# A selective-scan block on one core: decays in a ring of three PSUM banks, and ten state indices weighed by GpSimd

## The chip, the cores and the metric

The kernel runs on one core of a Trainium2 chip. The metric is the device time of one execution in microseconds (us); smaller is better. A core has five engines that are programmed separately and meet at semaphores: PE (TensorE, matrix products), DVE (VectorE), ACT (ScalarE), POOL (GpSimd) and SP (SyncE, which here only issues transfers).

## What is computed

The input is `x` (4 x 256 x 256) and a context (4 x 256 x 128). A state-space block takes the context, and a feed-forward layer with quantised weights follows. What matters here is the middle:

```
x_in  = in_proj_w @ context            # 256 channels
u     = silu(causal conv of x_in, 4 taps)
B, C  = x_proj_w @ u                   # 16 state indices each
delta = softplus(dt_proj_w @ ... + b)
for t in 0..255:                       # per batch, channel, state index n
    state[n] = state[n] * exp(delta_t * A[n]) + delta_t * u_t * B_t[n]
    y_t      = sum over n of state[n] * C_t[n]
y = (y + D * u) * silu(layernorm(x))
x = x + y;   x = x + ffn(layernorm(x)) # gate, value and output products, rounded to integers
```

## The kernel before

The four batches are two groups (g = 0, 1) of two batches; 256 channels are two halves of 128 partitions. One unit of the recurrence is one state index of one half, 128 partitions x 512 time steps (two batches). With 16 state indices, two halves and two groups there are 64 units, i = 0 to 63. The running state index is m = i // 2, from 0 to 31; m = 16 is where group 1 begins. A unit goes through these steps:

- **drive(m)**, POOL, L493 (L491 for m = 0): delta * u * B for both halves at once. B comes through a transfer, `b_wide`. Four drives can be in flight: drive(m) waits until both scans of m - 4 are done.
- **decay(i)**, ACT, L655: exp(delta * A) into a ring of ND buffers. Decay i waits until scan i - ND is done. In the kernel before ND is 5: buffers 0, 2 and 4 are PSUM banks (`decay`), buffers 1 and 3 lie in SBUF (`decay_sb`).
- **scan(i)**, DVE, L900: the recurrence over 512 steps as one instruction, from the decay and the drive, into a state buffer.
- **weighing**: state * C. For most indices DVE does it (L910), one unit at a time, with C broadcast over the partitions in a PSUM bank by PE (**spread(m)**, L1179, into `cwide`). For the indices in POOL_C, POOL does it (L503), both halves at once, from a second state buffer `pool_state` into `pool_wstate`, with C from a transfer, `c_wide`. On POOL the weighing of m stands right after drive(m + 3).
- **sum(i)**, PE, L1158: four 128x128 transposes add the weighed state into `ysum`. A unit weighed by DVE is summed at PE's step i + 2, one weighed by POOL at step 2m + 6.

DVE runs scan(0), scan(1), weighing of 0, scan(2), weighing of 1 and so on, without a weighing where POOL has it. Every engine's order is written out by hand: the lists at the top of the file say after which unit i an engine does a piece of the other work. DVE does the layer norm of x (`normalise`, L827) at i = 1 to 8, the splitting of C for group 1 (`split_c(1)`, from L867) at 14, the last steps of delta for group 1 (`deltas_rest`, L890 and L891) at 27, the gate of group 0 (`gate_and_add(0)`, L923) at 33, the FFN's input of group 0 at 37, and its values from 46 on. ACT does the silu of group 1's channels, two gates and the projection, with two table loads, after decay 14 (`ACT_U`, `ACT_PROJ`); the softplus parts of group 1 after decays 16 and 18; and the gate functions of the FFN after decays 44, 47, 56 and 58, with table loads behind 47 and 58. PE turns the quantised weights over (`PE_ROWS`, steps 21 to 31), and ACT reads them out of two work banks (`ACT_ROWS`). In POOL's queue four steps of a softplus stand behind drives 10 to 13, and `add_x`, scale parts and a residual behind drives 18, 20 and 21.

A scan of an index weighed by POOL waits, before it overwrites `pool_state`, for the weighing that read it last: `last_of_rank(i, EH)` is the unit two places back among POOL's. SP issues `b_wide` (two indices at a time, three buffers) and `c_wide` (two buffers) in one queue, in order of m.

```
def decays(i): ...
    if i >= ND:
        act.wait_ge(s_scan, i - ND + 1)
def last_of_rank(i, k): ...                 # k-th unit back, of the same kind (DVE's or POOL's)
POOL_C = (17, 21, 24, 26, 28)
```

Of the kernel before, what the change touches and what calls it, by code (L numbers as in the profile page):

```python
# [25 lines left out]
P = 128  # L26
B, L, DM, DI = 4, 256, 128, 256
G, BG = 2, 2
EH, LB = DI // P, L // P
NS, DR, TAPS = 16, 8, 4  # L30
GT = BG * LB
W = BG * L
HID = 4 * DI
HT = HID // P
BANK = 512
# [3 lines left out]
FLOOR = 1e-5  # L39
QMAX = 127.0  # L40
NDR = 4
NDP, NDS = 3, 2
ND = NDP + NDS
NB = 2
NBB = 3
NST = 3
# [24 lines left out]
PE_VAL, DVE_VAL, DVE_VAL2 = (45, 48, 59, 60), (46, 48, 60, 62), (47, 49, 61, 62)  # L71
ACT_QUANT, PE_TURN, ACT_TURN = (52, 54, 65, 68), (49, 54, 65), (53, 61, 67)
PE_OUT, DVE_OUT = (50, 58, 67), (51, 60)
POOL_C = (17, 21, 24, 26, 28)
POOL_WAIT, SUM_WAIT = 3, 6
TURNS, WARM = (6, 6), (20, 3)

# [1 line left out]
def on_pool(i):  # L79

    return i // EH in POOL_C


def rank(i):

    return sum(on_pool(k) == on_pool(i) for k in range(i))
# [55 lines left out]
def block_program(nc, x, ctx, in_proj_w, conv_w, conv_b, x_proj_w, dt_proj_w, dt_proj_b, A_log, D,  # L142
# [3 lines left out]
    with stack:  # L146
        def sb(name, shape, dt=F32):
            return stack.enter_context(nc.sbuf_tensor(name, shape, dt))

        def pb(name, shape, dt=F32):  # L150
            return stack.enter_context(nc.psum_tensor(name, shape, dt))

        def sem(name):
# [42 lines left out]
        aneg = sb("aneg", [P, EH, NS])  # L196
        skip = sb("skip", [P, G, EH, W])
        drive = sb("drive", [P, NDR, EH, W])
        decay_sb = [sb(f"decay_sb{i}", [P, W]) for i in range(NDS)]
        state = sb("state", [P, NST, W])  # L200
        wstate = sb("wstate", [P, NWS, W])
        pool_state = sb("pool_state", [P, EH, W])
        pool_wstate = sb("pool_wstate", [P, EH, W])
        c_wide = sb("c_wide", [P, 2, W])

# [30 lines left out]


        work = [pb(f"work{i}", [P, BANK]) for i in range(2)]
        decay_ps = [pb(f"decay{i}", [P, BANK]) for i in range(NDP)]
        decay = [decay_ps[0], decay_sb[0], decay_ps[1], decay_sb[1], decay_ps[2]]  # L240
        cwide = pb("cwide", [P, BANK])
        ysum = pb("ysum", [P, GT, DI])

        yflat = ysum[:].rearrange("p t e -> p (t e)")
        banks = [work[0][:], work[1][:], yflat[:, 0:BANK], yflat[:, BANK:2 * BANK],
                 *(d[:] for d in decay_ps), cwide[:]]
        bc_rows = nc.dram_tensor("bc_rows", (G * 2 * NS, W), F32, kind="Internal").ap()
        bias_split = nc.dram_tensor("bias_split", (2, PARTS, HID), BF16, kind="Internal").ap()

# [62 lines left out]
        def wait_weighed(eng, i):  # L312

            if on_pool(i):
                eng.wait_ge(s_poolw, rank(i) // EH + 1)
            else:
                eng.wait_ge(s_wst, rank(i) + 1)

        def wait_summed(eng, i):

            eng.wait_ge(s_ysum, SUMS.index(i) + 1)

        def last_of_rank(i, k):

            same = [n for n in range(i) if on_pool(n) == on_pool(i)]
            return same[-k] if len(same) >= k else None
# [13 lines left out]
        def _(sp):  # L340
# [41 lines left out]
            for g in range(G):  # L382
# [4 lines left out]
                for c in range(g * NS // NB, (g + 1) * NS // NB):  # L387
# [8 lines left out]
                    for m in range(c * NB, (c + 1) * NB):  # L396
                        if m in POOL_C:
                            k = POOL_C.index(m)
                            if k > 1:
# [11 lines left out]
        def _(pool):  # L411
# [84 lines left out]
            def weigh(m):  # L496

                k = POOL_C.index(m)
                pool.wait_ge(s_scan, EH * (m + 1))
                pool.wait_ge(s_cload[k % 2], 16 * (k // 2 + 1))  # L500
                if k:
                    wait_summed(pool, EH * POOL_C[k - 1] + EH - 1)
                nc.gpsimd.tensor_tensor(pool_wstate[:], pool_state[:], c_wide[:, k % 2].unsqueeze(1).to_broadcast([P, EH, W]),  # L503
                                        ALU.mult).then_inc(s_poolw, 1)

            def add_x(g):
# [47 lines left out]
            for g in range(G):  # L554
                for n in range(NS):
                    scan_drive(g * NS + n)
                    m = g * NS + n
                    if m - POOL_WAIT in POOL_C:
                        weigh(m - POOL_WAIT)
                    if m == POOL_SKIP:  # L560
                        skip_terms(1)
                    if m in POOL_SOFTPLUS:
                        softplus(POOL_SOFTPLUS.index(m))
                    if m == POOL_X1:
                        add_x(0)
                    if m == POOL_RSTD:
                        rstd(1)
                    if m == POOL_PARTS:
                        ffn_scale_parts(0, 0)
                    if m == POOL_X1B:  # L570
                        residual(0)
# [8 lines left out]
        def _(act):  # L580
# [62 lines left out]
            def decays(i):  # L643
# [5 lines left out]
                if i == 0:  # L649
                    act.wait_ge(s_forget, 1)  # L650
                if i >= ND:
                    act.wait_ge(s_scan, i - ND + 1)
                v = decay[i % ND][:].rearrange("p (b l) -> p b l", b=BG)
                d = delta[:, g, eh].rearrange("p (b l) -> p b l", b=BG)
# [152 lines left out]
        def _(dve):  # L807
# [22 lines left out]
            for t in decay:  # L830

                last = nc.vector.memset(t[:].rearrange("p (b l) -> p b l", b=BG)[:, :, 0:1], 0.0)
# [21 lines left out]
            for s in range(1, TAPS):  # L854
                dve.wait_ge(s_conv, s)
                last = nc.vector.scalar_tensor_tensor(v[:, :, s:], t[:, :, :L - s],
                                                      convw[:, 1, TAPS - 1 - s:TAPS - s], v[:, :, s:],
                                                      ALU.mult, ALU.add)
# [34 lines left out]
            def scan(i):  # L893
                dve.wait_ge(s_decay, i + 1)
                dve.wait_ge(s_drive, i + 1 if i < EH else i // EH + 2)
                last = last_of_rank(i, EH if on_pool(i) else NST)
                if last is not None:
                    wait_weighed(dve, last)
                dst = pool_state[:, i % EH] if on_pool(i) else state[:, rank(i) % NST]
                nc.vector.tensor_tensor_scan(dst, decay[i % ND][:], drive[:, i // EH % NDR, i % EH], 0.0,  # L900
                                             ALU.mult, ALU.add).then_inc(s_scan, 1)

# [98 lines left out]
            deltas(0, 1)  # L1001
            for i in range(G * UNITS):
                scan(i)
                if i and not on_pool(i - 1):
                    weigh(i - 1)
# [392 lines left out]
```

## Time and profile before

| what | value |
|---|---|
| time, median of 2 runs (range) | 240.57 us (238.10 to 243.03) |
| the profiled execution | 240.15 us |
| its span, first to last instruction | 238.0 us |
| mean granted TensorE clock | 0.76 |

The profiled execution is 2.15 us longer than its span, and lies 0.42 us below the median. A timeline row gives the start in us from the first instruction, the duration in us, the engine, the line, the operation with the tile written and the tiles read, their shapes and types, how many instructions the row merges, and in brackets the idle time ahead of it with what ended it. Starts are closer together than durations say: an engine begins the next instruction some 0.08 us before the last one is counted as ended.

### The profile page before, as it was taken

How to read it: one execution, taken by the hardware profiler on the slowest of the kernel's cores; microseconds unless marked ns; L12 is line 12 of the kernel's file. 1: busy time of each engine (PE TensorE's matmuls, PEld its weight loads, DVE VectorE, ACT ScalarE, POOL GpSimd, SP SyncE). 2: the span in 40 equal slices, each digit the busy share in tenths (PEclk: the TensorE clock that was granted, in tenths of full speed). 3: DMA queues.
4: the chain of work that ended last, by engine and by line, in shares of the span. 5: the costliest groups of instructions: out<-in, count | busy, mean ns of one | idle time of the engine just before them, and what ended most of it. 6: DMA issues, size and time to landing. Idle time of an engine off the chain costs nothing. (4 is left out here: it accounts for less than half of the span.)

```text
span 238.0 us, 2422 instructions
## 1 busy us (share of the span) xinstructions
PE 156.2 (66%) x711; PEld 98.3 (41%) x711; DVE 208.6 (88%) x296; ACT 129.3 (54%) x197; POOL 138.2 (58%) x127
## 2 busy tenths in 40 slices
PE   7981175583983573755700984954956768899984
PEld 6430132342732362644700650721555257444452
DVE  3889999999899999999999999999639997949671
ACT  2577781224699652277313699245935021666773
POOL 5045697444746999094895999997076201483000
PEclk9995559596785575699765796598575965999998
DMA  5985722202110410402021020305000000000001
GB/s 142 267 272 176 271 96 88 91 0 88 59 42 0 134 62 26 136 0 88 0 88 44 15 76 0 132 1 156 0 3 0 22 0 0 0 26 0 22 23 66
DMA packets 11970, 16.13 MB, mean 68 GB/s; under 512 B 3388, under 2 KB 8932, under 8 KB 11958
## 3 DMA queue, kind: packets, MB, share of 16 engines
q1 hardware_dynamic: 11958, 15.99, 20.7%
q8 instruction: 5, 0.08, 0.2%
q14 instruction: 7, 0.06, 0.1%
HBM read 14.80 MB, written 1.19 MB: 67 GB/s over the span
## 5 line engine op out<-in xcount | busy, mean ns | idle before, releaser
L493 POOL TENSOR_TENSOR drive<-du,b_wide 128x1024 f32<-128x1024 f32 x31 | 80.4, 2608 | 20.0 <-DVE state L900 14.1
L1158 PE MATMUL ysum<-ident,wstate 128*128 128x128 f32 x216 | 43.0, 351 | 7.0 <-DVE wstate L910 7.0
L1179 PE MATMUL cwide<-cparts,sel 128*128 128x512 bf16 x27 | 13.5, 501 | 48.0 <-DVE wstate L910 46.4
L1158 PEld LDWEIGHTS ysum<-ident,wstate 128*128 128x128 f32 x216 | 36.0, 186 | 14.7 <-DVE wstate L910 8.7
L900 DVE TENSOR_TENSOR_SCAN state<-decay_sb,drive 128x512 f32<-128x512 f32 x22 | 39.8, 1811 | 0.2 <-issue 0.2
L910 DVE TENSOR_TENSOR wstate<-state,cwide 128x512 f32<-128x512 f32 x54 | 35.5, 659 | 3.5 <-issue 2.0
L900 DVE TENSOR_TENSOR_SCAN state<-decay,drive 128x512 f32<-128x512 f32 x32 | 38.5, 1209 | 0.0
L655 ACT ACTIVATE decay<-delta,aneg 128x510 f32<-128x510 f32 x38 | 25.5, 683 | 11.9 <-DVE state L900 10.6
L655 ACT ACTIVATE decay_sb<-delta,aneg 128x510 f32<-128x510 f32 x26 | 18.6, 716 | 20.3 <-DVE state L900 13.0
L1179 PEld LDWEIGHTS cwide<-cparts,sel 128*128 128x128 bf16 x27 | 2.8, 105 | 58.3 <-DVE wstate L910 54.5
L1244 PE MATMUL work<-ternary,qT 128*128 128x512 bf16 x46 | 16.1, 440 | 6.4 <-DVE wtap L993 3.7
L503 POOL TENSOR_TENSOR pool_wstate<-pool_state,c_wide 128x1024 f32<-128x1024 f32 x5 | 12.7, 2547 | 9.5 <-PE ysum L1158 9.2
L718 ACT ACTIVATE wstage<-wstage,gam 128x512 f32<-128x512 f32 x16 | 10.7, 715 | 11.4 <-DVE gam L986 11.4
L1069 PE MATMUL work<-ident,wstage 128*128 128x128 f32 x80 | 14.2, 331 | 1.1 <-DVE wstage L978 1.1
L511 POOL TENSOR_TENSOR xhat<-xhat,x_in 128x1024 f32<-128x1024 f32 (+1 forms) x2 | 3.6, 1818 | 19.0 <-DVE xhat L928 15.4
L679 ACT ACTIVATE ternary<-work 128x512 bf16<-128x512 f32 x12 | 6.7, 595 | 13.0 <-PE work L1069 13.0
L1069 PEld LDWEIGHTS work<-ident,wstage 128*128 128x128 f32 x80 | 12.1, 176 | 2.0 <-DVE wstage L978 1.6
L900 DVE TENSOR_TENSOR_SCAN pool_state<-decay_sb,drive 128x512 f32<-128x512 f32 x4 | 9.6, 2400 | 3.6 <-POOL pool_wstate L503 3.6
L978 DVE SCALAR_TENSOR_TENSOR wstage<-work,gam,wstage 128x512 f32<-128x512 f32 x12 | 8.6, 741 | 3.4 <-ACT wstage L705 3.4
L724 ACT ACTIVATE gT<-work 128x512 bf16<-128x512 f32 x8 | 4.6, 594 | 12.2 <-PE work L1069 12.2
L1121 PE MATMUL work<-ctxT,wtapT 128*128 128x512 f32 x16 | 10.9, 786 | 0.0
L1158 PE MATMUL ysum<-ident,skip 128*128 128x128 f32 x16 | 3.8, 420 | 10.8 <-issue 8.7
(184 smaller groups left out, 328.8 us busy)
## 6 DMA issues: line engine op xcount, KB each, us to landing
b_wide<-bc_rows SPq DMA_DIRECT2D x16, 512.0 KB, 3.6
c_wide<-bc_rows SPq DMA_DIRECT2D x5, 256.0 KB, 3.6
x_in<-in_x SPq DMA_DIRECT2D x2, 512.0 KB, 4.7
wstage<-in_L_ffn_gate_w SPq DMA_DIRECT2D x1, 1024.0 KB, 8.1
wstage<-in_L_ffn_val_w SPq DMA_DIRECT2D x1, 1024.0 KB, 10.5
wstage<-in_L_ffn_out_w SPq DMA_DIRECT2D x1, 1024.0 KB, 8.3
ctx_in<-in_ctx SPq DMA_DIRECT2D x2, 256.0 KB, 4.2
out<-wtap SPq DMA_DIRECT2D x4, 128.0 KB, 1.7
```

The costliest lines, as they stand in the source:

```text
L493: nc.gpsimd.tensor_tensor(drive[:, m % NDR], du[:, m // NS], rows.unsqueeze(1).to_broadcast([P, EH, W]), ALU.mult).then_inc(s_drive, 1)
L503: nc.gpsimd.tensor_tensor(pool_wstate[:], pool_state[:], c_wide[:, k % 2].unsqueeze(1).to_broadcast([P, EH, W]), ALU.mult).then_inc(s_pool ...
L655: nc.scalar.activation(v[:, :, 1:L], d[:, :, 1:L], ACT.Exp, scale=aneg[:, eh, n:n + 1]).then_inc(s_decay, 1)
L718: nc.scalar.activation(v, v, ACT.Copy, bias=MAGIC, scale=gam[:, 6, t:t + 1]).then_inc(s_gq, 1)
L900: nc.vector.tensor_tensor_scan(dst, decay[i % ND][:], drive[:, i // EH % NDR, i % EH], 0.0, ALU.mult, ALU.add).then_inc(s_scan, 1)
L910: nc.vector.tensor_tensor(wstate[:, rank(i) % NWS], state[:, rank(i) % NST], cwide[:], ALU.mult).then_inc(s_wst, 1)
L978: release(nc.vector.scalar_tensor_tensor(v, bank[:], gam[:, 3, t:t + 1], v, ALU.mult, ALU.mult), name)
L1069: return nc.tensor.matmul(dst, lhsT=src, rhs=ident[0:src.shape[0], 0:src.shape[0]], start=True, stop=True, is_transpose=True, **flags)
L1121: last = nc.tensor.matmul(t[:], lhsT=wtapT[:, k, eh], rhs=ctxT[:, g, :, k:k + L], start=k == 0, stop=k == TAPS - 1)
L1158: last = nc.tensor.matmul(ysum[:, k, eh * P:(eh + 1) * P], lhsT=src[:, k * P:(k + 1) * P], rhs=ident[:], start=start and k % LB == 0, stop ...
L1179: nc.tensor.matmul(cwide[:], lhsT=sel[:, m % NS], rhs=cparts[:, m // NS], start=True, stop=True).then_inc(s_cwide, 1)
L1244: nc.tensor.matmul(bank[:], lhsT=qT[:, d, t * P:(t + 1) * P], rhs=wT[:, d, cols], start=d == 0, stop=False)
```

## The change

The two decay buffers in SBUF go, so that the ring has three buffers, all PSUM banks. POOL weighs ten state indices instead of five: 2, 5, 8, 13 and 19 are added. `pool_state` gets two buffers of both halves, so that a scan for POOL waits for the weighing before the last one. `pool_wstate` keeps one buffer. Nothing else moves: all lists of places stay.

```diff
-NDP, NDS = 3, 2
-ND = NDP + NDS
+ND = 3
+NPS = 2
...
-POOL_C = (17, 21, 24, 26, 28)
+POOL_C = (2, 5, 8, 13, 17, 19, 21, 24, 26, 28)
...
-        decay_sb = [sb(f"decay_sb{i}", [P, W]) for i in range(NDS)]
...
-        pool_state = sb("pool_state", [P, EH, W])
+        pool_state = sb("pool_state", [P, NPS, EH, W])
...
-        decay_ps = [pb(f"decay{i}", [P, BANK]) for i in range(NDP)]
-        decay = [decay_ps[0], decay_sb[0], decay_ps[1], decay_sb[1], decay_ps[2]]
+        decay = [pb(f"decay{i}", [P, BANK]) for i in range(ND)]
...
-                 *(d[:] for d in decay_ps), cwide[:]]
+                 *(d[:] for d in decay), cwide[:]]
...
-                nc.gpsimd.tensor_tensor(pool_wstate[:], pool_state[:], c_wide[:, k % 2].unsqueeze(1).to_broadcast([P, EH, W]),
+                nc.gpsimd.tensor_tensor(pool_wstate[:], pool_state[:, k % NPS], c_wide[:, k % 2].unsqueeze(1).to_broadcast([P, EH, W]),
...
-                last = last_of_rank(i, EH if on_pool(i) else NST)
+                last = last_of_rank(i, EH * NPS if on_pool(i) else NST)
...
-                dst = pool_state[:, i % EH] if on_pool(i) else state[:, rank(i) % NST]
+                dst = pool_state[:, rank(i) // EH % NPS, i % EH] if on_pool(i) else state[:, rank(i) % NST]
```

## Rows read from the trace of the kernel before

**Rows 1.** The page, busy time of each engine

```profile
PE 156.2 (66%) x711; PEld 98.3 (41%) x711; DVE 208.6 (88%) x296; ACT 129.3 (54%) x197; POOL 138.2 (58%) x127
```

**Rows 2.** Table by windows, first and last of six, 40 to 160 us

```profile
40.00:60.00 20.00, 10.71 (x36) 6.30 (x37) 20.00 (x22) 6.78 (x10) 9.40 (x4) 0.72 0.15 53
...
140.00:160.00 20.00, 14.23 (x57) 7.48 (x56) 19.79 (x21) 11.90 (x16) 19.71 (x8) 0.74 0.12 39
```

The columns are the stretch, its length, the busy time (and count) of PE, PE's weight loads, DVE, ACT and POOL, the granted TensorE clock as a share of full speed, the share of the DMA engines and GB/s.

**Rows 3.** Groups by line and shape: busy us, mean ns, idle before

```profile
L493 POOL TENSOR_TENSOR drive<-du,b_wide 128x1024 f32<-128x1024 f32 x31 | 80.4, 2608 | 20.0 <-DVE state L900 14.1 <-DVE du L891 5.9
...
L900 DVE TENSOR_TENSOR_SCAN state<-decay_sb,drive 128x512 f32<-128x512 f32 x22 | 39.8, 1811 | 0.2 <-issue 0.2
L900 DVE TENSOR_TENSOR_SCAN state<-decay,drive 128x512 f32<-128x512 f32 x32 | 38.5, 1209 | 0.0
...
L910 DVE TENSOR_TENSOR wstate<-state,cwide 128x512 f32<-128x512 f32 x54 | 35.5, 659 | 3.5 <-issue 2.0 <-DVE state L900 1.5
...
L503 POOL TENSOR_TENSOR pool_wstate<-pool_state,c_wide 128x1024 f32<-128x1024 f32 x5 | 12.7, 2547 | 9.5 <-PE ysum L1158 9.2 <-DVE pool_state L900 0.3
...
L900 DVE TENSOR_TENSOR_SCAN pool_state<-decay_sb,drive 128x512 f32<-128x512 f32 x4 | 9.6, 2400 | 3.6 <-POOL pool_wstate L503 3.6
```

**Rows 4.** Timeline of DVE: scans 1 and 3; scan 22, a weighing, scan 23

```profile
29.11 2.85 DVE L900 TENSOR_TENSOR_SCAN state<-decay_sb,drive 128x512 f32<-128x512 f32 x1 [0.17 <-issue]
...
36.55 3.37 DVE L900 TENSOR_TENSOR_SCAN state<-decay_sb,drive 128x512 f32<-128x512 f32 x1
...
85.55 1.21 DVE L900 TENSOR_TENSOR_SCAN state<-decay,drive 128x512 f32<-128x512 f32 x1
86.69 0.66 DVE L910 TENSOR_TENSOR wstate<-state,cwide 128x512 f32<-128x512 f32 x1
87.27 3.34 DVE L900 TENSOR_TENSOR_SCAN state<-decay_sb,drive 128x512 f32<-128x512 f32 x1
```

**Rows 5.** Timeline of POOL, beside scan 23

```profile
87.16 2.36 POOL L471 TENSOR_TENSOR du<-pre,du 128x1024 f32<-128x1024 f32 x1
```

**Rows 6.** Timeline of DVE: one normalise

```profile
46.24 2.14 DVE L827 TENSOR_SCALAR xhat<-x_in,mv,nv 128x256 f32<-128x256 f32 x1
```

**Rows 7.** Timeline of ACT: decay 14

```profile
57.39 0.69 ACT L655 ACTIVATE decay<-delta,aneg 128x510 f32<-128x510 f32 x1 [1.31 <-DVE state L900]
```

**Rows 8.** Timeline of DVE: scan 11, weighing of 12

```profile
59.57 1.37 DVE L900 TENSOR_TENSOR_SCAN state<-decay_sb,drive 128x512 f32<-128x512 f32 x1
...
65.28 0.69 DVE L910 TENSOR_TENSOR wstate<-state,cwide 128x512 f32<-128x512 f32 x1 [0.75 <-DVE state L900]
```

**Rows 9.** Timeline of POOL: first softplus step; drives 14 and 15

```profile
73.23 1.84 POOL L463 TENSOR_SCALAR du<-mag 128x1024 f32<-128x1024 f32 x1 [5.22 <-ACT lnw L634]
...
89.48 5.59 POOL L493 TENSOR_TENSOR drive<-du,b_wide 128x1024 f32<-128x1024 f32 x2
```

**Rows 10.** Timeline of DVE: first instruction of deltas_rest, scan 28, gate_and_add(0)

```profile
98.36 1.21 DVE L890 TENSOR_TENSOR delta<-du,lnw 128x1024 f32<-128x1024 f32 x1
...
100.82 1.22 DVE L900 TENSOR_TENSOR_SCAN state<-decay_sb,drive 128x512 f32<-128x512 f32 x1
...
112.12 1.21 DVE L923 TENSOR_TENSOR xhat<-ysum,szT 128x1024 f32<-128x1024 f32 x1
```

**Rows 11.** Timeline of DVE: weighing of 40, scan 48

```profile
137.39 0.69 DVE L910 TENSOR_TENSOR wstate<-state,cwide 128x512 f32<-128x512 f32 x1 [0.78 <-DVE state L900]
...
153.73 2.26 DVE L900 TENSOR_TENSOR_SCAN pool_state<-decay_sb,drive 128x512 f32<-128x512 f32 x1
```

**Rows 12.** Timeline of POOL: drives 22 to 24

```profile
139.16 7.88 POOL L493 TENSOR_TENSOR drive<-du,b_wide 128x1024 f32<-128x1024 f32 x3
```

**Rows 13.** Timeline of DVE: weighing of 54, scan 56, scan 61

```profile
172.20 0.69 DVE L910 TENSOR_TENSOR wstate<-state,cwide 128x512 f32<-128x512 f32 x1 [1.97 <-issue]
176.48 3.25 DVE L900 TENSOR_TENSOR_SCAN pool_state<-decay_sb,drive 128x512 f32<-128x512 f32 x1 [3.59 <-POOL pool_wstate L503]
...
187.34 1.21 DVE L900 TENSOR_TENSOR_SCAN state<-decay_sb,drive 128x512 f32<-128x512 f32 x1
```

## The prediction

> **What bounds the kernel now.** First the page's busy times: DVE is busy 88% of the span, the other engines 41 to 66% [rows 1]. In the table by windows DVE's busy time is 19.0 to 20.0 of 20 us in each of the six windows from 40 to 160 us [rows 2], the lowest 19.02, so the scan stage, from scan 0 to about 199 us, is DVE's. What follows, about 39 us, is the FFN of group 1, which the change does not touch.
>
> Then the groups by line, kept apart by shape: the same scan takes 1.209 us with its decay in PSUM (32 times), 1.811 us with it in SBUF (22 times), and 2.400 us on average for the four into `pool_state` [rows 3]. The timeline tells why. Scan 22 (PSUM) takes 1.21 us; scan 23 (SBUF) starts at 87.27 and takes 3.34 [rows 4]. POOL began an instruction at 87.16 that lasted 2.36 [rows 5], to 89.52, and 89.52 + 1.1 is the end of scan 23. A scan that reads two SBUF operands waits for the POOL instruction that was there first; one that reads a PSUM operand does not, nor does a weighing, whose C lies in PSUM (0.659 on average). Other DVE work has it too: a normalise took 2.14 [rows 6].
>
> **The change part by part.**
>
> *Decays in PSUM.* Removed: 22 x (1.811 - 1.209) + 4 x (2.400 - 1.209) = 13.2 + 4.8 = 18.0 us of DVE [rows 3]. Undisturbed SBUF scans take 1.21 to 1.22 [rows 10, 13], the PSUM ones 1.21 [rows 3, 4], so nothing is charged for PSUM. By the Trainium skill (Perfetto Trace Analysis, Optimizing Scalar/DVE Operations) a DVE access to PSUM carries some 65 ns more overhead than one to SBUF; by that the sum would be smaller by 26 x 0.065 = 1.7 us, an estimate. The trace does not agree with it here, and the measurement decides.
>
> *Ten fewer weighings on DVE.* From start to start a weighing takes 0.58 (86.69 to 87.27 [rows 4]): 10 x 0.58 = 5.8 us.
>
> *Five more on POOL.* 2.36 each undisturbed (the same shape as rows 4; the means of 2.55 and 2.61 [rows 3] contain waits for DVE): 11.8 us, on an engine that is busy 138 of 238.
>
> *Two `pool_state` buffers.* Scan 56 waited 3.59 for the one buffer [rows 13]; now the weighing before the last is enough, which is long done.
>
> If DVE alone set the pace, this would be 18.0 + 5.8 + 3.6 = 27.4 us. It will not, because:
>
> *The ring has three buffers.* A decay waits for the scan three back instead of five. ACT loses a lead of two scans, 2 x 1.71 (scan and weighing, 85.55 to 87.27 [rows 4]) = 3.4 us, and each of ACT's longer pieces now stands in front of DVE. What is queued behind a waiting decay on ACT is that other work, and PE and POOL wait for it. So I carry DVE's clock through the stage, marker by marker; gains are against the old start.
>
> 1. *To scan 11.* Old start 59.57 [rows 8]. Off go 1.64 and 2.16 for scans 1 and 3 (to 1.21 [rows 4]), two weighings (4 and 5) for 1.16, and an estimated 0.85 because the normalises meet a POOL that runs ahead (0 to 1.7 are the ends, 1.7 being one collision less, 2.14 - 0.40). New start 53.8, end 55.0.
>
> 2. *ACT's block after decay 14.* Decay 14 began at 57.39, when scan 9 had ended [rows 7]. Now it needs scan 11: 55.0, a gain of only 2.4. Behind it stand two table loads, two silus, two gates and the projection; PE waits for these in order, and its spread(6) comes behind. The weighing of 12 started 65.28 - 57.39 = 7.89 after decay 14 [rows 7, 8]; PE is a little earlier with what stands ahead, so I take 7.6 (7.2 to 7.9): 62.6. DVE has only scans 12 and 13 in between and idles about 5.5 us. Gain there, and at split_c(1): 2.7, not 5.8.
>
> 3. *To scan 28.* The second softplus part stands after decay 18, which now needs scan 15, behind split_c(1). So POOL's softplus begins at 72.9, as good as before (73.23 [rows 9]). From there POOL has softplus 0, drive 11, weighing 8 (new), softplus 1, drive 12, softplus 2, drive 13, softplus 3: 1.84 + 1.95 for the two with a constant and 6 x 2.35: 17.9 us, to 90.8. DVE waits some 0.7 for drive 12 and 1.2 for drive 13. It reaches deltas_rest at about 91.4, while drives 14 and 15 run. Before, POOL was through with them at 95.07 (89.48 + 5.59) and deltas_rest came at 98.36, free of collisions [rows 9, 10]. Now its two instructions wait for one drive each: done at 97.7 instead of 100.82. Gain 3.1 (6.5 if nothing collided).
>
> 4. *To gate_and_add(0), 112.12 [rows 10].* Weighings 26 and 27 are gone, but PE and ACT must still pass the weight rows between them, where ACT's read after decay 31 now needs scan 28, and PE must add 32 sums. DVE could be there at 108.1; with PE at its slow clock the sums end at 112.7. I take 109.0, near the lower end, since PE's rows already ran fast from 100 us on. Gain 3.1 (-0.6 to 4.0).
>
> 5. *To the weighing of 40, 137.39 [rows 11].* The path there is normalise, scale parts on POOL, turns on PE, reads on ACT, spread(20). DVE already waited 0.78 for it; the weighings of 38 and 39 that go lie beside it. Gain stays 3.1.
>
> 6. *To scan 48, 153.73 [rows 11].* Here POOL sets drives: three ran in 7.88 from 139.16 [rows 12], and the weighing of m = 19 now stands between drives 22 and 23. Drive 22 ends 0.8 earlier without collisions, drive 23 only at 145.45 (old clock), and DVE waits 1.8 for it. ACT's block after decay 47 starts after scan 44 instead of 42 and holds the first value product another 1.2. The collisions of scans 43 and 46, 1.6 each, pay for that. Gain +0.5.
>
> 7. *To the weighing of 54, 172.20 [rows 13].* The collisions of 48 and 51 go, but decay 56 needs scan 53; PE gets ACT's reads of the gate so much later that spread(27), for which DVE waits 1.97 [rows 13], comes no earlier than before on the old clock. Gain of 6 and 7 together 0.2.
>
> 8. *To scan 61, 187.34 [rows 13].* Off go 3.59 and 3.25 - 1.21 = 2.04 at scan 56 and 0.4 at scan 58: 6.0. New waits take some 2.6 back: decay 59 behind ACT's last block, spread(29), drive 30, which stands behind the weighing of 26 on POOL, and the output product. Gain +3.4.
>
> From there to the end nothing changes. Sum: 3.1 + 0.2 + 3.4 = 6.7 us. The profiled execution took 240.15, so 233.45; the median of the runs lies 0.42 above it, so **234 us**, 2.7% below 240.57. About 2% (4.8 us, to 235.8) is what a measurement of this kernel can tell from no change. Step 4's ends (-3.7 to +0.9), step 3 (up to 3.4 more) and some 2 us each for the hand-carried waits of 6 to 8 make the forecast's own range 229 to 239.
>
> **The rivals.**
>
> *More is kept.* PE keeps its fast clock, deltas_rest finds gaps, ACT's blocks hide: only the 5.5 idle of step 2 and the 1.9 of step 3 are lost of 27.4: 240.15 - 20.0 + 0.4 = 220.5. For it: DVE is never idle for long before. Against: steps 2 and 3 set later marks absolutely, whatever DVE wins ahead of them.
>
> *No change: POOL's longer hold.* Each weighing moved gives DVE 0.58 and keeps POOL on SBUF for 2.36. DVE work that still collides (eight normalises before, four after, clips, deltas_rest) waits for it: 5 x 2.36 = 11.8 less the 3.5 counted in step 3 is 8.3 more, 241.8. For it: the 2.14 of [rows 6]. Against: most of the DVE time left is scans and weighings, which read PSUM. Beside it stands the Trainium skill (same page and section), which warns that offloading work between DVE and GpSimd might not help, as they share an SBUF read port; it goes with the collision of [rows 4, 5], and by that rule alone the time is this one.
>
> *Slower: the ring.* ACT enters seven pieces (after decays 14, 16, 18, 47, 53, 56, 58) two scans later. If what hangs on each is on DVE's path for the full 3.4, that is 23.8, and two POOL weighings ahead of drives that DVE waits for add 4.7: 28.5 against the 27.4 less the 3.6 that then reappears, 23.8. The time is 245.3; it decides from a mean of 2.7 us a piece on. For it: step 2, where the piece costs all of that. Against: several of these pieces waited for PE or DVE anyway.
>
> That the change does not do what it says (PSUM scans disturbed by ACT's write to the next bank) has against it 32 scans at 1.209 with ACT and POOL at work; no chance of its own.
>
> **How the numbers follow.** Forecast 0.55, more kept 0.12, no change 0.20, slower 0.13. Of the forecast's 229 to 239 some seven tenths lie below 235.8: faster 0.39 + 0.12 = 0.51; within 2%: 0.16 + 0.20 = 0.36; slower 0.13. The range reaches 1 us under 229, since that side has little left, and to 243 above, past the second rival: **228 to 243**.
>
> **What would show it.** All 64 scans at 1.2 us. DVE idle of 5 to 6 us ahead of the weighing of 12, and after it deltas_rest at 5 us or more for its two instructions. POOL without a gap from its first softplus step to drive 15. An idle DVE ahead of scan 46, and none of 3.6 ahead of scan 56. Wrong it would be if scans exceed 1.3 us, if the weighing of 12 has no long wait, or if DVE's busy time falls by under 15 us.

## The result and the profile after

The changed kernel takes 226.57 us (median of 11 runs, 224.53 to 230.91), the kernel before beside it 238.77 (10 runs, 238.01 to 243.03). The ratio is 0.9443 [0.9405, 0.948]: 5.6% faster, or 238.77 x 0.0557 = 13.3 us. It compares the faster runs of the two kernels, without four of after (228.6 us and more) and one of before that count as a slower state; the medians over all differ by 12.2. The forecast was 6.7 us, and the time lies below its range. The profiled execution after took 224.68 us with a span of 222.7, which is 1.9 below its median, while that of before lay 1.4 above; so the two traces differ by 15.3 us of span, 2 more than the ratio says.

The page of the kernel after: the engines' busy times, then two groups (busy us, mean ns, idle ahead). They answer to [rows 1] and to POOL's part of [rows 3].

```profile
PE 147.9 (66%) x706; PEld 91.6 (41%) x706; DVE 185.6 (83%) x284; ACT 129.2 (58%) x197; POOL 138.0 (62%) x132
...
L491 POOL TENSOR_TENSOR drive<-du,b_wide 128x1024 f32<-128x1024 f32 x31 | 74.4, 2417 | 3.0 <-DVE state L898 1.8
...
L501 POOL TENSOR_TENSOR pool_wstate<-pool_state,c_wide 128x1024 f32<-128x1024 f32 x10 | 23.6, 2363 | 9.8 <-PE ysum L1156 8.5
```

The groups of DVE in the kernel after, by line and shape, to be laid beside [rows 3]:

```profile
L898 DVE TENSOR_TENSOR_SCAN state<-decay,drive 128x512 f32<-128x512 f32 x44 | 52.4, 1208 | 1.0 <-issue 1.0
L908 DVE TENSOR_TENSOR wstate<-state,cwide 128x512 f32<-128x512 f32 x44 | 29.1, 663 | 11.4 <-issue 11.4
L898 DVE TENSOR_TENSOR_SCAN pool_state<-decay,drive 128x512 f32<-128x512 f32 x20 | 24.3, 1214 | 0.3 <-ACT decay L653 0.3
...
L825 DVE TENSOR_SCALAR xhat<-x_in,mv,nv 128x256 f32<-128x256 f32 x8 | 6.7, 838 | 0.0
...
L889 DVE TENSOR_TENSOR du<-delta,u 128x1024 f32<-128x1024 f32 x1 | 3.2, 3175 | 0.1
...
L888 DVE TENSOR_TENSOR delta<-du,lnw 128x1024 f32<-128x1024 f32 x1 | 2.8, 2775 | 0.0
```

All 64 scans take 1.2 us. DVE's busy time falls by 23.0 us. POOL does five weighings more, 23.6 us instead of 12.7, in no more time. A drive now takes 2417 ns instead of 2608, which gives 31 x 0.19 = 5.9 us back; the other half comes from shorter instructions of POOL's other work. And DVE now stands idle ahead of weighings for 11.4 us, which was 3.5. So in these two traces about two thirds of what DVE was relieved of became time (15.3 of 23.0).

Where it came from is seen stage by stage. Each stage begins at the start of the instruction named; "before" is worked out from [rows 7, 8, 10, 11, 13], "forecast" from the prediction's steps, "after" from the timeline of the kernel after, all in us.

| stage | before | forecast | after | gain beyond forecast |
|---|---|---|---|---|
| start to decay 14 | 57.39 | 55.0 | 51.34 | 3.7 |
| to weighing of 12 | 7.89 | 7.6 | 9.04 | -1.4 |
| to scan 28 | 35.54 | 35.1 | 33.01 | 2.1 |
| to gate_and_add(0) | 11.30 | 11.3 | 11.66 | -0.4 |
| to weighing of 40 | 25.27 | 25.3 | 24.15 | 1.1 |
| to scan 48 | 16.34 | 15.8 | 15.47 | 0.4 |
| to weighing of 54 | 18.47 | 18.8 | 18.63 | 0.1 |
| to scan 61 | 15.14 | 11.7 | 9.33 | 2.4 |
| to the end | 50.66 | 50.7 | 50.07 | 0.6 |

Three stages carry the miss: the first, the one to scan 28, and the one to scan 61. The timeline of DVE in the kernel after, at these places (start, duration, and idle ahead in brackets):

```profile
34.86 1.21 DVE L898 TENSOR_TENSOR_SCAN pool_state<-decay,drive 128x512 f32<-128x512 f32 x1
36.00 0.66 DVE L908 TENSOR_TENSOR wstate<-state,cwide 128x512 f32<-128x512 f32 x1
36.58 0.75 DVE L825 TENSOR_SCALAR xhat<-x_in,mv,nv 128x256 f32<-128x256 f32 x1
37.24 1.21 DVE L898 TENSOR_TENSOR_SCAN pool_state<-decay,drive 128x512 f32<-128x512 f32 x1
38.38 1.30 DVE L825 TENSOR_SCALAR xhat<-x_in,mv,nv 128x256 f32<-128x256 f32 x1
39.60 1.21 DVE L898 TENSOR_TENSOR_SCAN state<-decay,drive 128x512 f32<-128x512 f32 x1
...
50.09 1.21 DVE L898 TENSOR_TENSOR_SCAN pool_state<-decay,drive 128x512 f32<-128x512 f32 x1
...
60.38 0.69 DVE L908 TENSOR_TENSOR wstate<-state,cwide 128x512 f32<-128x512 f32 x1 [6.84 <-issue]
...
87.41 2.77 DVE L888 TENSOR_TENSOR delta<-du,lnw 128x1024 f32<-128x1024 f32 x1
90.29 3.17 DVE L889 TENSOR_TENSOR du<-delta,u 128x1024 f32<-128x1024 f32 x1
...
163.30 0.69 DVE L908 TENSOR_TENSOR wstate<-state,cwide 128x512 f32<-128x512 f32 x1 [1.91 <-issue]
163.90 1.22 DVE L898 TENSOR_TENSOR_SCAN pool_state<-decay,drive 128x512 f32<-128x512 f32 x1
...
171.97 0.75 DVE L976 SCALAR_TENSOR_TENSOR wstage<-work,gam,wstage 128x512 f32<-128x512 f32 x1 [0.22 <-PE work L1249]
172.63 1.21 DVE L898 TENSOR_TENSOR_SCAN state<-decay,drive 128x512 f32<-128x512 f32 x1
```

The first six rows: scans start 2.36 to 2.38 us apart, whether a weighing stands between them or not. Where the weighing is gone (scan 5 at 37.24), the normalise is longer by just that: 1.30 against 0.75. The row at 50.09 is scan 11, 9.5 us earlier than in [rows 8]. The 6.84 ahead of the weighing of 12 is ACT's block, the 2.77 and 3.17 are deltas_rest colliding, and scan 56 (163.90) follows its weighing without the 3.59 of [rows 13]. POOL beside it, in the timeline of the kernel after:

```profile
27.68 11.85 POOL L491 TENSOR_TENSOR drive<-du,b_wide 128x1024 f32<-128x1024 f32 x5
...
70.78 1.06 POOL L461 TENSOR_SCALAR du<-mag 128x1024 f32<-128x1024 f32 x1 [11.09 <-ACT lnw L632]
...
76.44 1.05 POOL L465 TENSOR_SCALAR du<-du 128x1024 f32<-128x1024 f32 x1
...
86.73 5.66 POOL L491 TENSOR_TENSOR drive<-du,b_wide 128x1024 f32<-128x1024 f32 x2
```

Five drives in 11.85 us are 2.37 each: POOL runs without a gap, although five normalises fall between (the run with the normalises on ACT, below, has 11.65 for its five, 2.33 each). And two tables by windows of the kernel after (columns as under [rows 2]), the block and the stage to scan 61:

```profile
51.34:60.38 9.04, 6.20 (x19) 4.11 (x19) 2.20 (x3) 6.13 (x8) 8.31 (x5) 0.62 0.25 87
...
163.30:172.63 9.33, 6.46 (x47) 4.45 (x44) 9.11 (x11) 7.93 (x12) 8.38 (x4) 1.00 0.01 3
```

In the block DVE works 2.20 of 9.04 us. In the second stage it is busy for 9.11 of 9.33, with PE's granted clock at full speed. The same stage before:

```profile
172.20:187.34 15.14, 9.80 (x46) 7.61 (x44) 11.55 (x12) 5.78 (x9) 10.24 (x4) 0.68 0.01 1
```

### The profile page after: what moved, and what is told of

Its sections match the earlier page's. It is cut to its first block, busy times and chain, and to the rows that moved or that the text cites. A ratio compares the mean times of both kernels' runs of the same rounds, so it can differ in the third digit from the quotient of the medians.

```text
span 222.7 us, 2405 instructions
## 1 busy us (share of the span) xinstructions
PE 147.9 (66%) x706; PEld 91.6 (41%) x706; DVE 185.6 (83%) x284; ACT 129.2 (58%) x197; POOL 138.0 (62%) x132
## 3 DMA queue, kind: packets, MB, share of 16 engines
q1 hardware_dynamic: 12678, 17.30, 23.6%
## 4 chain that ended last, share of the span: by engine, by line
PE 19%; DVE 18%; ACT 6%; POOL 6%; issue 6%; DVEq 0%; POOLq 0%
PE work L1242 3%; PE ysum L1156 3%; POOL drive L491 2%; PE work L1282 2%; DVE xhat L825 2%; PE decay L1067 2%; DVE wstate L908 2%; DVE pool_state L898 2%; DVE state L898 2%; ACT gT L722 2%; PE work L1249 2%; DVE gam L981 2%; ACT decay L653 2%; DVE wstage L976 1%; PE decay L1242 1%
## 5 line engine op out<-in xcount | busy, mean ns | idle before, releaser
L491 POOL TENSOR_TENSOR drive<-du,b_wide 128x1024 f32<-128x1024 f32 x31 | 74.4, 2417 | 3.0 <-DVE state L898 1.8
L653 ACT ACTIVATE decay<-delta,aneg 128x510 f32<-128x510 f32 x64 | 42.9, 685 | 44.4 <-DVE state L898 24.2
L898 DVE TENSOR_TENSOR_SCAN state<-decay,drive 128x512 f32<-128x512 f32 x44 | 52.4, 1208 | 1.0 <-issue 1.0
L1156 PE MATMUL ysum<-ident,wstate 128*128 128x128 f32 x176 | 32.9, 331 | 9.5 <-DVE wstate L908 9.4
L908 DVE TENSOR_TENSOR wstate<-state,cwide 128x512 f32<-128x512 f32 x44 | 29.1, 663 | 11.4 <-issue 11.4
L1156 PEld LDWEIGHTS ysum<-ident,wstate 128*128 128x128 f32 x176 | 26.3, 172 | 16.9 <-DVE wstate L908 12.2
L501 POOL TENSOR_TENSOR pool_wstate<-pool_state,c_wide 128x1024 f32<-128x1024 f32 x10 | 23.6, 2363 | 9.8 <-PE ysum L1156 8.5
L898 DVE TENSOR_TENSOR_SCAN pool_state<-decay,drive 128x512 f32<-128x512 f32 x20 | 24.3, 1214 | 0.3 <-ACT decay L653 0.3
L1067 PEld LDWEIGHTS work<-ident,wstage 128*128 128x128 f32 x80 | 11.7, 173 | 12.8 <-ACT ternary L677 8.1
L1156 PE MATMUL ysum<-ident,pool_wstate 128*128 128x128 f32 x80 | 13.3, 321 | 1.7 <-POOL pool_wstate L501 1.7
L1156 PEld LDWEIGHTS ysum<-ident,pool_wstate 128*128 128x128 f32 x80 | 11.9, 170 | 2.8 <-POOL pool_wstate L501 2.1
L981 DVE TENSOR_REDUCE gam<-wstage 128x1 f32<-128x1024 f32 x8 | 9.8, 1220 | 0.3
L1249 PE MATMUL work<-bias_rows,acol 9*128 9x512 bf16 x23 | 9.5, 422 | 0.0
## 6 DMA issues: line engine op xcount, KB each, us to landing
wstage<-in_L_ffn_val_w SPq DMA_DIRECT2D x1, 1024.0 KB, 10.2
```

What stands on the lines that cost most here:

```text
L491: nc.gpsimd.tensor_tensor(drive[:, m % NDR], du[:, m // NS], rows.unsqueeze(1).to_broadcast([P, EH, W]), ALU.mult).then_inc(s_drive, 1)
L501: nc.gpsimd.tensor_tensor(pool_wstate[:], pool_state[:, k % NPS], c_wide[:, k % 2].unsqueeze(1).to_broadcast([P, EH, W]), ALU.mult).then_i ...
L653: nc.scalar.activation(v[:, :, 1:L], d[:, :, 1:L], ACT.Exp, scale=aneg[:, eh, n:n + 1]).then_inc(s_decay, 1)
L908: nc.vector.tensor_tensor(wstate[:, rank(i) % NWS], state[:, rank(i) % NST], cwide[:], ALU.mult).then_inc(s_wst, 1)
L981: link(nc.vector.tensor_reduce(gam[:, 5, t:t + 1], gv[:, t], axis=AX.X, op=ALU.max, apply_absolute_value=True))
L1067: return nc.tensor.matmul(dst, lhsT=src, rhs=ident[0:src.shape[0], 0:src.shape[0]], start=True, stop=True, is_transpose=True, **flags)
```

## The experiments

Every ratio is to the kernel before, on the same chip. Edits are against the changed kernel unless said otherwise. Letters are the theories of the expectations.

**The two halves of the change.** First the PSUM ring alone:

```diff
-NPS = 2
+NPS = 1
...
-POOL_C = (2, 5, 8, 13, 17, 19, 21, 24, 26, 28)
+POOL_C = (17, 21, 24, 26, 28)
```

> Decays in three PSUM banks, but POOL weighs the old five indices from one state buffer. Theory A (the collisions of the SBUF scans were dearer than their own rows show, since they held POOL up too, and they are most of the gain): 228 to 232 us beside a before of 238.8, all 64 scans at 1.2, mean drive near 2.4. Rival B (the weighings moved to POOL are what was undervalued): 235 or more.

228.86 us, 0.9616 [0.9571, 0.9661]: A. The ring alone carries 3.8 of the 5.6%. Its 31 drives fall to 2381 ns as well, so that it is the SBUF scans that lengthened POOL's drives. Scan 56 still waits 2.75 for POOL.

Then the ten indices alone, in the kernel before:

```diff
-POOL_C = (17, 21, 24, 26, 28)
+POOL_C = (2, 5, 8, 13, 17, 19, 21, 24, 26, 28)
```

> The old ring of five with two SBUF buffers, POOL weighs ten indices, one state buffer. Theory A: the ten weighings save 5.8 us of DVE, but POOL's added 11.8 us meet the 26 SBUF scans, whose mean rises above 1.81: 235 to 241 us. Rival B: 232 or less.

247.88 us, 1.0388 [1.0337, 1.044]: slower than either theory has it. A's mechanism is there, but its range ended at 241; B fell. One line's view (durations in ns as min/median/max, then what its idle time waited for):

```profile
L900 DVE TENSOR_TENSOR_SCAN state<-decay_sb,drive x18: 1193/2134/3365, 28.6 to 204.5; 128x512 f32<-128x512 f32 x18
...
  POOL pool_wstate L503: 7.9, 2
```

With more of POOL's work beside them the SBUF scans get longer: all 26 take 54.7 us, where before they took 49.4. And two scans wait 7.9 us for the one `pool_state`, where before it was 3.6. The two halves are not additive: without the ring the ten indices cost 9.6 us, with ring and second buffer they cost none.

**The second state buffer.**

```diff
-NPS = 2
+NPS = 1
```

> The changed kernel with one state buffer for POOL's units instead of two. Theory A: scan 56 again waits for POOL's weighing of m = 26, which waits for PE, so 3 to 5 us above the changed kernel's 226.6, and no other wait of a scan on POOL. Rival C (the late stage was won by PE's clock, not by the buffer): within 1 us of it.

232.54 us, 0.9765 [0.9727, 0.9802]: by the ratios 7.7 us above the changed kernel, and some 3.6 above the ring alone. A is right in kind and short in size: not one wait but two, in DVE's timeline of this run. C, the clock, falls: from the weighing of 54 to scan 61 PE's granted clock is 1.00 here too, and the stage takes 11.86 us, 2.5 more than with two buffers.

```profile
134.19 1.22 DVE L898 TENSOR_TENSOR_SCAN pool_state<-decay,drive 128x512 f32<-128x512 f32 x1 [3.57 <-POOL pool_wstate L501]
...
171.53 1.22 DVE L898 TENSOR_TENSOR_SCAN pool_state<-decay,drive 128x512 f32<-128x512 f32 x1 [2.75 <-POOL pool_wstate L501]
```

The first is at scan 42: with m = 19 added, the buffer of one index is asked for by m = 21 before POOL is through. So the ten indices need the second buffer.

**One index fewer ahead of ACT's block** (m = 5 back on DVE):

```diff
-POOL_C = (2, 5, 8, 13, 17, 19, 21, 24, 26, 28)
+POOL_C = (2, 8, 13, 17, 19, 21, 24, 26, 28)
```

> The changed kernel with m = 5 (units 10 and 11) weighed by DVE again, so POOL has nine indices. Theory A (DVE idles ahead of the weighing of 12 for ACT's block, as step 2 has it): the idle shrinks by up to 1.2 us and the time stays within 0.5 us of the changed kernel. Rival D (DVE sets the pace there): 1.2 us more.

224.45 us, 0.9438 [0.9395, 0.948]: the same as with ten. DVE's idle time ahead of the weighing of 12 falls from 6.84 to 3.14, and that weighing starts at 59.90 instead of 60.38. A: weighings taken off DVE just ahead of the block only lengthen its wait. But A allowed 1.2 us of the 3.7. The rest is a shorter block: decay 14 starts 2.0 us later here, and from it to the weighing of 12 it is 6.52 us instead of 9.04, since ACT waits 0.44 us for PE in it instead of 2.87.

**A shorter ring.** Two of the three banks are used:

```diff
-ND = 3
+ND = 2
```

> The changed kernel with a ring of two PSUM banks: ACT loses one more scan of lead (1.1 to 1.7 us) ahead of each of its pieces. Theory A (a piece of ACT's work longer than the lead stalls DVE, a shorter one does not, and the forecast's slower rival was wrong since most pieces are 2 us): the pieces of 2.0 to 2.6 us (weight sums, rounding, softplus) are now longer than the lead of one scan and weighing, about ten of them at 0.5 to 1.5 us, and the three long blocks cost 1.5 more each: 10 to 18 us above the changed kernel, 235 to 243. Rival F (the lead hardly matters): under 4 us above.

240.66 us, 1.0077 [1.0044, 1.011]: one buffer less costs some 15 us by the ratios (14 by the medians), inside A's range; F fell. DVE idles 19.6 us ahead of its weighings (11.4 with three) and 5.1 ahead of scans. So the ring's length has a steep price here; the forecast's fear of a short ring was about one buffer too early.

**deltas_rest two units later.**

```diff
-DVE_SPLIT, DVE_DELTA = 14, 27
+DVE_SPLIT, DVE_DELTA = 14, 29
```

> The changed kernel with the last steps of delta of group 1 on DVE after scan 29 instead of 27, when POOL is through with drives 14 and 15. Theory A (they collide with these two drives, 5.9 us for 2.45 us of work): the two take 2.4 to 3 us, gate_and_add(0) comes 1.5 to 3 us earlier, and the time falls by 1 to 3 us. Rival G (POOL's drive 16 waits for them and sets what follows, so a later place loses what it wins): within 0.7 us or slower.

224.51 us, 0.938 [0.93, 0.9459]; the interval overlaps the changed kernel's, so the time alone does not tell. In the trace its two instructions take 1.22 and 1.23 us instead of 2.77 and 3.17, but DVE waits 1.69 for a decay ahead of scan 28, and a clip of the weights (`ternary`) collides for 2.58 instead of 2.06. Scan 34 starts at 104.74 instead of 106.18: 1.4 of 3.5 us stay.

**The old five indices with two state buffers.**

```diff
-POOL_C = (2, 5, 8, 13, 17, 19, 21, 24, 26, 28)
+POOL_C = (17, 21, 24, 26, 28)
```

> The changed kernel with the old five indices on POOL, but two state buffers: against the run with the ring alone (228.9 us) it adds only the second buffer, against the changed kernel it lacks only the five added weighings. Theory A (the weighings give something where DVE sets the pace, m = 8, 13 and 26 to 28, and nothing for m = 5 and 19): 226 to 227.5 us, 1 to 2 us above the changed kernel. Rival H (the second buffer is all there is beyond the ring): equal to the changed kernel within 0.5 us. Rival B (the weighings are the rest): 228 or more.

227.22 us, 0.951 [0.9442, 0.9577], which touches the changed kernel's interval. By the ratios the five added weighings are worth 0.7% here, some 1.6 us, as A has it, and by the intervals perhaps nothing, as H has it; B fell. The profiled run (229.54, the longest of its four) shows something else, in DVE's timeline:

```profile
34.73 0.69 DVE L908 TENSOR_TENSOR wstate<-state,cwide 128x512 f32<-128x512 f32 x1 [0.40 <-PE cwide L1177]
35.34 2.56 DVE L825 TENSOR_SCALAR xhat<-x_in,mv,nv 128x256 f32<-128x256 f32 x1
...
39.53 0.72 DVE L825 TENSOR_SCALAR xhat<-x_in,mv,nv 128x256 f32<-128x256 f32 x1
...
41.88 2.13 DVE L825 TENSOR_SCALAR xhat<-x_in,mv,nv 128x256 f32<-128x256 f32 x1
...
45.65 0.40 DVE L825 TENSOR_SCALAR xhat<-x_in,mv,nv 128x256 f32<-128x256 f32 x1
```

One wait of 0.40 for PE, and the normalise behind it comes just after POOL has begun a drive: 2.56 instead of 0.74. From there long and short alternate, as in the kernel before. Scan 11 starts at 55.2; in the ring-alone run, which is the same program up to there, at 51.7. Such a wait does not always cost: the run without m = 5 has one of 0.35 at the same place and a normalise of 2.60 behind it, the run with deltas_rest at 29 one of 0.32 and a normalise of 0.41.

**The cost of the normalises.** Each covers 8 of its 256 columns; the rest of the layer norm of x is left out (its buffer is set to zero there), so that only the time of this run is read.

```diff
-nc.vector.tensor_scalar(dst[:, t], src[:, t], mv[:, t, 0:1], nv[:, 1, t:t + 1],
+cols = slice(0, 8) if src is x_in else slice(0, DI)
+nc.vector.tensor_scalar(dst[:, t, cols], src[:, t, cols], mv[:, t, 0:1], nv[:, 1, t:t + 1],
```

> The changed kernel with the layer norm of x done on 8 of 256 columns only (the other columns of the normalised x are zero, set by POOL once ahead of the scans), so that the eight normalises cost DVE about 0.1 us each and keep no port. Theory A (step 1 was mis-sized, and what DVE wins ahead of scan 11 passes through ACT's block to the end, since the block starts with scan 11): scan 11 starts 4 to 6 us earlier and the time falls by 3 to 6 us. Rival E (as the forecast argued, ACT's block and POOL's softplus set the later marks whatever DVE wins ahead): scan 11 earlier, the time within 1.5 us.

227.21 us, 0.9501 [0.9436, 0.9566]: no gain, and the premise of both theories, that the instruction gets short, was wrong. DVE's timeline, beside which POOL's five drives took 11.65 us, 2.33 each:

```profile
34.39 0.68 DVE L827 TENSOR_SCALAR xhat<-x_in,mv,nv 128x8 f32<-128x8 f32 x1
...
38.44 1.27 DVE L827 TENSOR_SCALAR xhat<-x_in,mv,nv 128x8 f32<-128x8 f32 x1
```

An instruction on a thirty-second of the data lasts nearly as long (0.75 and 1.30 at full width), so that most of it is the wait for POOL's instruction to end. Scan 11 starts at 50.0, as in the changed kernel.

**ACT's block cut in two.** PE makes the projection first, and the gates of group 0 become copies at decays 20 and 21, with one silu over both after decay 30:

```diff
-PE_Z, ACT_Z = (10, 11, 34, 36), (37, 38)
+PE_Z, ACT_Z, ACT_Z0, ACT_ZSILU = (18, 19, 34, 36), (37, 38), (20, 21), 30
...
                     channels(1)
-                    gates(0, ACT.Silu)
-                    gates(1, ACT.Silu)
```

> The changed kernel with ACT's block after decay 14 cut: silu of the two channel halves, table load and projection stay, PE projects before it turns x over, and the two gates of group 0 become plain copies after decays 20 and 21, with one silu over both and two table loads after decay 30, where ACT idles 6.4 us. Theory A (step 2: DVE idles ahead of the weighing of 12 for the length of this block): the idle of 6.8 us falls to 2 to 4, scan 14 comes 3 to 4 us earlier, and the time falls by 2 to 4 us. Rival E (later marks are set by POOL's softplus and drives, so that the gain is given back before gate_and_add(0)): scan 14 earlier, the time within 1 us.

226.81 us, 0.9498 [0.9421, 0.9576]: no gain in time, as E had it. The trace is less clear: decay 14 to the weighing of 12 takes 7.51 instead of 9.04, with 5.31 idle, because ACT now waits 2.48 for PE's projection, which takes 3.60 us; but this run's scan 0 began at 28.2 instead of 26.3, which hides the 1.5. So the gates are only part of what DVE waits for; what their cut is worth by itself is left open.

**The normalises on ACT.** The eight of x go to ACT's activations behind decays 1 to 8 (scale and bias; POOL makes the bias in two small steps):

```diff
+                if 1 <= i <= B * LB:
...
+                    nc.scalar.activation(xhat[:, i - 1], x_in[:, i - 1], ACT.Identity, bias=nb[:, 1, i - 1:i],
+                                         scale=nv[:, 1, i - 1:i]).then_inc(s_xhat, 1)
...
-                if 1 <= i <= B * LB:
-                    normalise(xhat, x_in, i - 1, i, s_xhat)
```

> The changed kernel with the eight normalises of x on ACT (scale and bias from POOL) after decays 1 to 8, where ACT waits 1.6 us per decay; DVE has no instruction left there that needs POOL's port. Theory A (DVE was held to POOL's instruction ends, 2.37 us a unit, not by the width of the normalise, and what it wins ahead of scan 11 moves ACT's block and all behind it): a unit takes 1.71 us, scan 11 starts 4 to 6 us earlier, the weighing of 12 too, and the time falls by 3 to 6 us. Rival E (later marks stand still): scan 11 earlier, the time within 1.5 us of the changed kernel.

221.78 us, 0.9271 [0.9198, 0.9345]: A, and E fell. Scan 11 starts at 45.9 instead of 50.1, scan 14 at 56.4 instead of 61.0, scan 28 at 88.8 instead of 93.4, and the span ends 3.1 earlier. What DVE wins ahead of scan 11 goes through.

**All three** (deltas_rest at 29, the block cut, the normalises on ACT), the edits as above:

> The changed kernel with three edits together: delta's last steps after scan 29, the split block, and the normalise on ACT. Theory A: most of the three gains add, 217 to 220 us. Rival E: what one wins hides what another wins, 222 or more.

220.0 us, 0.9207 [0.9153, 0.926]: at the edge of A, 2 short of E. It is not told apart from the normalises on ACT alone.

**The normalises on ACT, and the old five indices** (the edit for the normalises, and this):

```diff
-POOL_C = (2, 5, 8, 13, 17, 19, 21, 24, 26, 28)
+POOL_C = (17, 21, 24, 26, 28)
```

> The run with the normalise on ACT (221.8 us, 0.927 of before) with the old five indices on POOL: the worth of the five added weighings where no normalise of DVE can fall out of step with POOL. Theory A (they give where DVE sets the pace, m = 2, 8 and 13, at 1.16 us each, less what POOL's 2.36 each costs at the two delta instructions): 1 to 3 us slower, ratio 0.931 to 0.940. Rival H (beyond the ring and the second buffer there is nothing): within 0.7 us.

218.53 us, 0.9169 [0.9137, 0.9201]. A missed the sign, and H the size: with fewer weighings on POOL it is the best median of all, 3 us below the one with ten (whose interval it only just touches; by the ratios it is 2.4, and the spans are 216.5 and 219.6). Where ten lose, in DVE's timeline with ten:

```profile
82.83 2.77 DVE L901 TENSOR_TENSOR delta<-du,lnw 128x1024 f32<-128x1024 f32 x1
85.71 3.17 DVE L902 TENSOR_TENSOR du<-delta,u 128x1024 f32<-128x1024 f32 x1
...
96.77 2.05 DVE L958 TENSOR_SCALAR ternary<-ternary 128x2048 bf16<-128x2048 bf16 x1
...
125.59 0.69 DVE L921 TENSOR_TENSOR wstate<-state,cwide 128x512 f32<-128x512 f32 x1 [3.64 <-issue]
```

and with five:

```profile
84.02 1.40 DVE L901 TENSOR_TENSOR delta<-du,lnw 128x1024 f32<-128x1024 f32 x1
85.52 1.23 DVE L902 TENSOR_TENSOR du<-delta,u 128x1024 f32<-128x1024 f32 x1
...
95.37 0.69 DVE L958 TENSOR_SCALAR ternary<-ternary 128x2048 bf16<-128x2048 bf16 x1
```

With ten, DVE is at deltas_rest 1.2 us earlier (82.83 against 84.02) and then collides for 3.3 us (5.94 against 2.63), and once more at the clip (1.4): POOL's drives 14 and 15 begin at 82.17 there, and with five, without the weighing of m = 8 ahead of them, at 79.66, so that they are through by 84.33. Against that, with five a later clip collides (2.61 against 0.67), and the 3.64 ahead of the weighing of 40 is gone. Scan 48 starts at 138.6 with five and at 141.1 with ten.

## Why the prediction was wrong, step by step

The direction and much of the mechanism held: collisions of scans gone, gains stopped by ACT's block, deltas_rest colliding at 5 us or more for its two, no 3.59 ahead of scan 56. Of what was listed as showing it only the idle time ahead of the weighing of 12 lay outside, 6.84 for 5 to 6. The size missed by 8.6 us of span (15.3 against 6.7). Three terms of the sum made most of it: the normalises, the two POOL steps in front of deltas_rest, and the new waits ahead of scan 61.

**Step 1, the normalises: 2.6 us too little.** The term "an estimated 0.85 (0 to 1.7)" measured 10.2 - 6.7 = 3.5; even its upper end was too low. The group in the kernel before:

```profile
L827 DVE TENSOR_SCALAR xhat<-x_in,mv,nv 128x256 f32<-128x256 f32 x8 | 10.2, 1269 | 0.0
```

I counted collisions fewer, and priced the rest as in [rows 6]. What happens instead is that DVE falls into step with POOL. Once no scan is stopped, a unit of DVE work (scan 1.14, weighing 0.58, normalise) is a little shorter than a drive; the normalise waits for the running drive to end, gets in, and the next unit starts there. The wait is then some 0.35 us (0.75 against the 0.40 of an undisturbed one) and not 1.7, and POOL loses next to nothing (2.37 us a drive against 2.33). The runs with 8 columns, with the lost step, and with the normalises on ACT each show a side of it. How much is won is in part luck: in the runs whose decays are all in PSUM and whose normalises are whole and on DVE the eight take 6.4 to 9.5 us, 9.5 in the one that lost the step early. Most of the rest of the 3.7 at this mark is the start of scan 0, 26.30 against 27.14, which varies between runs (26.3 to 28.2 in these) and is no gain of the change. By the Trainium skill (SBUF — State Buffer, Who interferes with whom) where a DVE instruction contends with GpSimd, whichever of the two issues first has the shared ports for its whole instruction, and the other is fully blocked. The 8-column run agrees: 0.68 and 1.27 us for almost no data.

**Step 2, the block: 1.4 us too much gain.** I carried 7.9 over as 7.6; it took 9.04. The idle time is 6.84 where I had 5.5. The term that was mis-sized is PE's part of the block: spread(6) stands behind the projection on PE, which the forecast took to come a little earlier, and the projection alone took 1.35 us longer. PE's timeline before, after, and in the run without m = 5:

```profile
62.95 1.88 PE L1133 MATMUL work<-u,xpM 128*128 128x512 f32 x4
56.69 3.23 PE L1131 MATMUL work<-u,xpM 128*128 128x512 f32 x4
57.49 1.97 PE L1131 MATMUL work<-u,xpM 128*128 128x512 f32 x4
```

PE's granted clock from decay 14 to the weighing of 12 was 0.69, 0.62 and 0.88 in these, and the stage took 7.89, 9.04 and 6.52 us. In the changed kernel PE had stood idle for 3.89 us before this work; whether that is why its clock was low was not tried. That decay 14 needs scan 11 and that the gain ahead of the block is what counts there was right.

**Step 3, POOL's queue: 2.1 us too little.** The order and the collision of deltas_rest came as written, and the softplus began 2.45 us earlier than before (2.1 earlier than forecast) because the block did. The term that was mis-sized is "1.84 + 1.95": these durations of before contained waits for SBUF scans. Undisturbed the two steps take 1.06 and 1.05, 1.7 us less, and the 0.7 and 1.2 us that DVE was to wait for drives 12 and 13 did not come.

**Steps 4 to 7** came within 0.4 us each, but for step 5, which gained 1.1 where I had nothing. No experiment bears on it, and its cause stays open. The expected idle time ahead of scan 46 is there, at 1.01.

**Step 8, the new waits: 2.4 us too little.** What went off was 6.0 as forecast. Of the 2.6 of new waits 0.22 appeared. Decay 59, spread(29) and drive 30 were in time, and the output product took 1.03 us in a stage of full granted clock, where before it had taken 1.92; PE's timeline before and after:

```profile
183.40 1.92 PE L1284 MATMUL work<-ternary,gT 128*128 128x256 bf16 x8
170.15 1.03 PE L1282 MATMUL work<-ternary,gT 128*128 128x256 bf16 x8 [1.69 <-ACT gT L722]
```

What gave PE that clock stays open. That the stage got denser without the wait of scan 56 is not enough: both runs with the PSUM ring and one state buffer have a wait of 2.75 there, and the granted clock in this stage is 1.00 in the one with ten indices (11.86 us) and 0.74 in the ring-alone run (13.30).

**The rivals.** "More kept" (220.5) lies 6 us from the median, the forecast 7; yet of its conditions only PE's clock came, in one stage, while the block stayed and deltas_rest collided. My argument against it, that steps 2 and 3 set later marks absolutely, fell with the normalises on ACT: of 4.2 us won at scan 11, 3.1 are left at the end. "Slower: the ring" needed 2.7 us for each of ACT's pieces; ring and weighings of the five old indices gained 3.8%, and only a ring of two is slower than before, by 0.8%. "POOL's longer hold" did not decide the change, but its mechanism is real: the ten indices alone cost 3.9%, with SBUF scans 5.3 us longer in sum (and 4.3 us more of waits for the one state buffer, which is not this rival's), and with the normalises on ACT taking five of them back brought 2 to 3 us. That is also what the Trainium skill's warning that moving work between DVE and GpSimd might not help (Perfetto Trace Analysis, Optimizing Scalar/DVE Operations) comes to here. The same section's overhead for PSUM is not in the trace: 44 scans at 1208 ns with a PSUM decay, against 1.21 to 1.22 us undisturbed with one in SBUF [rows 10, 13].

The 2.36 for a weighing on POOL, put down to rows 4, stands in [rows 5]; the ten of the changed kernel took 2363 ns each.

So most of the gain is the ring's (3.8 of 5.6%), the second buffer makes the ten indices harmless, and these themselves are worth some 0.7% at best guess and, once the normalises leave DVE, probably a loss of some 1%, as the two intervals just touch.

## What to carry to other kernels

A duration read beside a contended port is work plus wait on both engines: before pricing a step that stays, ask for its undisturbed row (here 1.06 for 1.84), because the change that takes the contention away shortens the other engine too. Two engines that exclude each other can settle into a rhythm in which a collision costs only the difference of their periods; count collisions by laying the two queues side by side, not at the price of the worst one. Moving work to the engine that shares the port pays only while nothing on the first engine meets it; here the better move was of the colliding instructions to ACT.

## What the runs showed of the hardware that had not been expected

- DVE gets in at the end of a running POOL instruction even where POOL has the next one ready, and POOL's period hardly grows: 2.37 us a drive with a normalise between each two, 2.33 in the run where the normalises are on ACT.
- In step with POOL, the duration of a DVE instruction hardly depends on its width (0.68 us for 8 columns, 0.75 for 256).
- The rhythm is fragile: one wait of 0.40 us for PE cost 3.5 us by scan 11, while one of 0.32 at the same place cost nothing that the trace shows.
- POOL's instruction with a constant took 1.84 us beside SBUF scans and 1.06 without.
